# Macaron block on eight cores: eight buffers of x instead of five in the first FFN, and the transposes of the normalised tiles one tile later

## The chip, the cores and the metric

The kernel runs on all 8 cores of one Trainium2 chip. Each core computes one of the 8 sequences of the batch, with the same program and no exchange between cores. The metric is the device time of the slowest core, in microseconds (us).

## The reference, cut to what matters

Each sequence has 2048 tokens of 2048 values. One block is an FFN with quantised weights and activations at half weight, a gated recurrent layer, and the same FFN again; each reads the layer norm of its input and adds to it.

```
def ffn(x, weight):                       # weight 2048 x 2048, turned into -1, 0, 1
    alpha = max(mean(|weight|), 1e-8)
    w_q = clip(round(weight / alpha), -1, 1)
    beta = max(max(|x|, per token) / 127, 1e-8)
    x_q = clip(round(x / beta), -127, 127)
    return (x_q @ w_q.T) * alpha * beta

x = x + 0.5 * ffn(layernorm(x), weight)
x = x + attn(layernorm(x), ...)           # two projections, conv, gates, scan, output projection
x = x + 0.5 * ffn(layernorm(x), weight)
```

## The kernel before, in words

The program of each engine is written out by hand, and each engine runs its instructions in the order in which they are written. Engines wait for each other by semaphores. The change lies in the first stage, the first FFN, which works on 16 tiles of 128 tokens; everything after it (projections, gates, output projection, second FFN) is as it was.

What happens to a tile j of x in the first FFN:

- **GpSimd** (POOL) issues the load of x(j) into a buffer (`load_x`) and, when the tile is finished, the store to DRAM (`store_x`). There are five buffers, so x(j+5) takes the place of x(j) and waits for the store of tile j and for its normalised copy zn(j).
- **VectorE** (DVE) takes mean and variance (`moments`, L1442 and L1444), the largest absolute value (`largest`, L1449 to L1453), and writes the quantised tile xq (`quantise`, L1468).
- **ScalarE** (ACT) computes the reciprocal deviation (`rstd`, L1135), subtracts the mean (`center`, L1143) and scales (`scale`, L1149) between these.
- **SyncE** (SP) issues the DMA that turns xq into xqT (`turn_xq`, L522).
- **TensorE** (PE) multiplies xqT by the two halves of the weight: (j,0) and (j,1), 32 matmuls of 128x512 each (`ffn_mm`, L833). VectorE adds each half to x (`evacuate`, L1485), which frees the PSUM bank: three banks go round.
- The finished tile is normalised for the next layer: VectorE takes its mean (`mean`, L1575), ScalarE sums squares (`squares`, L1178) and writes the normalised tile zn (`normalise`, L1182 to L1185; there is one zn buffer), TensorE transposes it in 16 small matmuls (`flip_zn`, L902), and ScalarE copies the result into the activations Z of the projections (`zn_out`, L1192).

In the steady part TensorE runs tile j, then `flip_zn(j-1)`, then tile j+1. ScalarE's round for it is

```
squares(j - 1); rstd(j + 2); center(0, j + 2)
normalise(j - 1); scale(0, j + 2); zn_out(j - 1)
```

and VectorE's round is

```
evacuate(j - 1, 1); mean(j - 1); quantise(0, j + 1)
moments(0, j + 2); evacuate(j, 0); largest(0, j + 2)
```

At the start (tiles 0 to 2) the three tiles share each weight piece as it is quantised; in the rows below tile 3 is the first that runs by itself, and tiles 0 to 4 are the ones loaded before the stage's first stores.

Of the kernel before, what the change touches and what calls it, by code (L numbers as in the profile page):

```python
# [21 lines left out]
NX = (5, 7)  # L22
# [68 lines left out]
NPAIR = NTL // 2  # L91

# [158 lines left out]
def allocate(nc, E_, M, S):  # L251
# [10 lines left out]
    x1 = [at("x%d" % i, D, F32, 132 + 8 * i) for i in range(5)]  # L262
# [74 lines left out]
    def sems(name, n):  # L337
        return [sem("%s%d" % (name, i)) for i in range(n)]
# [17 lines left out]
    S.x_in = sems("x_in", NX[1])  # L356
    S.x_st = sems("x_st", NX[1])
# [124 lines left out]

def x_count(f, j):

    s = j % NX[f]
    earlier = len(range(s, NTL, NX[0])) if f == 1 and s < NX[0] else 0
    return 16 * (j // NX[f] + 1 + earlier)


def load_x(eng, M, S, f, j):  # L490
    src = M.xN if f == 0 else M.s_x2
    s = j % NX[f]
    if j >= NX[f]:
        eng.wait_ge(S.x_st[s], x_count(f, j - NX[f]))
        if f == 0:
            eng.wait_ge(S.zn_done, j - NX[f] + 1)
    if f == 1:
        wait_x2(eng, S, j)
    eng.dma_start(out=M.x[f][s][:], in_=src[rows(j), :]).then_inc(S.x_in[s], 16)


def store_x(eng, M, S, f, j):
    dst = M.s_x1 if f == 0 else M.OUT
    if f == 0:
# [3 lines left out]
    s = j % NX[f]  # L508
    eng.dma_start(out=dst[rows(j), :], in_=M.x[f][s][:]).then_inc(S.x_st[s], 16)


def sync_program(sp, M, S):
# [116 lines left out]
    s = 15 % NX[1]  # L629
# [17 lines left out]
def gpsimd_program(po, M, S):  # L647
# [14 lines left out]
    def add_bo(j):  # L662
        po.wait_ge(S.x_st[j % NX[0]], x_count(0, j))
        po.dma_start(out=M.s_x1[rows(j), :], in_=M.vbo.to_broadcast([128, D]),
                     accum_op=ALU.add).then_inc(S.bo_acc, 16)
# [164 lines left out]
def tensor_program(pe, M, S):  # L830
# [292 lines left out]
def scalar_program(a, M, S):  # L1123
# [48 lines left out]
    def squares(j):  # L1172
# [251 lines left out]
def vector_program(v, M, S):  # L1424
# [54 lines left out]
    def evacuate(j, h):  # L1479
# [3 lines left out]
        x = M.x[0][j % NX[0]]  # L1483
# [524 lines left out]
```

## Time and profile before

| what | us |
|---|---|
| median of 3 runs (1951.53 to 1954.57) | 1952.29 |
| the profiled execution's own time | 1957.48 |
| its span on the slowest core (core 0) | 1956.0 |
| spans of the 8 cores | 1926.1 to 1956.0 |

The span runs from the first to the last instruction of a core. The rows further down come from the profiled execution and from core 0, where no other core is named. Times in them are us from the start of the span.

### The profile page before, as it was taken

How to read it: one execution, taken by the hardware profiler on the slowest of the kernel's cores; microseconds unless marked ns; L12 is line 12 of the kernel's file. 1: busy time of each engine (PE TensorE's matmuls, PEld its weight loads, DVE VectorE, ACT ScalarE, POOL GpSimd, SP SyncE). 2: the span in 40 equal slices, each digit the busy share in tenths (PEclk: the TensorE clock that was granted, in tenths of full speed). 3: DMA queues.
4: the chain of work that ended last, by engine and by line, in shares of the span. 5: the costliest groups of instructions: out<-in, count | busy, mean ns of one | idle time of the engine just before them, and what ended most of it. 6: DMA issues, size and time to landing. Idle time of an engine off the chain costs nothing.

```text
span 1956.0 us, 23894 instructions; the slowest of 8 cores (1926.1 to 1956.0 us)
## 1 busy us (share of the span) xinstructions
PE 1824.8 (93%) x8582; PEld 830.8 (42%) x8582; DVE 1166.4 (60%) x1352; ACT 795.5 (41%) x734; POOL 178.1 (9%) x305
## 2 busy tenths in 40 slices
PE   0589999997999999989999999999995999999998
PEld 0234444443444444434444444444442444444443
DVE  6766662653227777756565665665654656675554
ACT  4678775221223333324656656566560000001110
POOL 2001101242111110000000000000010000000000
PEclk9999999998999999999999999999997999999999
DMA  9667545699876764454343443433378987658763
GB/s 301 211 167 206 171 140 141 117 182 175 138 131 115 133 131 86 127 125 89 80 107 69 93 82 72 91 71 75 77 174 211 220 190 225 192 143 253 225 186 119
DMA packets 144021, 285.58 MB, mean 146 GB/s; under 512 B 70176, under 2 KB 74400, under 8 KB 131616
## 3 DMA queue, kind: packets, MB, share of 16 engines
q0 software_dynamic: 37936, 183.00, 42.8%
q1 hardware_dynamic: 105968, 101.05, 17.9%
q8 instruction: 70, 1.15, 0.3%
q14 instruction: 47, 0.39, 0.1%
HBM read 240.49 MB, written 102.76 MB: 175 GB/s over the span
## 4 chain that ended last, share of the span: by engine, by line
PE 83%; DMA 8%; DVE 3%; ACT 2%; issue 2%; POOL 1%; another core or an unknown queue 0%; SPq 0%; DVEq 0%; ACTq 0%; POOLq 0%
PE pp L1073 28%; PE pp L995 20%; PE pp L1088 13%; PE pp L833 9%; PE pp L882 9%; DMA wf<-WfT 2%; DMA wo<-WO 2%; DMA w<-WP 2%; PE pp L947 1%; PE pp L1008 1%; DVE uacc L1721 1%; DMA u<-s_u 1%; PE pp L902 1%; DMA wr<-s_w 1%; DMA x<-xN 0%
## 5 line engine op out<-in xcount | busy, mean ns | idle before, releaser
L833 PE MATMUL pp<-wq,xqT 128*128 128x512 fp8e4 x1024 | 227.6, 384 | 3.6 <-ACT wq L1234 2.9
L995 PE MATMUL pp<-tz,ws 128*128 128x512 f16 x912 | 203.2, 379 | 2.7 <-DVE pp L1698 2.7
L1073 PE MATMUL pp<-u,wgt 128*128 128x512 bf16 x760 | 171.9, 382 | 3.1 <-ACT pp L1363 3.1
L1073 PE MATMUL pp<-u,gs 128*128 128x512 bf16 x760 | 171.8, 382 | 2.1 <-DVE pp L1865 2.1
L1073 PE MATMUL pp<-tu,gs 128*128 128x512 bf16 x760 | 170.2, 379 | 0.0
L1088 PE MATMUL pp<-wo,gatA 128*128 128x512 bf16 x640 | 141.5, 384 | 20.7 <-DMA wo<-WO 20.7
L833 PEld LDWEIGHTS pp<-wq,xqT 128*128 128x128 f16 x1024 | 100.2, 99 | 124.6 <-issue 9.9
L995 PE MATMUL pp<-z,wv 128*128 128x512 f16 x608 | 139.4, 383 | 12.9 <-DMA w<-WP 12.9
L1088 PE MATMUL pp<-wo,gatB 128*128 128x512 bf16 x640 | 138.6, 379 | 0.0
L995 PEld LDWEIGHTS pp<-tz,ws 128*128 128x128 bf16 x912 | 89.0, 98 | 110.7 <-issue 3.2
L1568 DVE SCALAR_TENSOR_TENSOR z<-pp,tok,z 128x1024 f32<-128x1024 f32 (+1 forms) x57 | 71.9, 1264 | 77.6 <-PE pp L882 77.6
L1721 DVE SCALAR_TENSOR_TENSOR uacc<-rin,vecs,uacc 128x2045 f32<-128x2045 f32 (+1 forms) x40 | 93.9, 2348 | 37.9 <-ACT uacc L1312 35.8
L882 PE MATMUL pp<-wr,S 128*128 128x512 fp8e4 x512 | 113.3, 379 | 1.5 <-DMA wr<-s_w 1.5
L1073 PEld LDWEIGHTS pp<-u,wgt 128*128 128x128 bf16 x760 | 74.6, 98 | 94.4 <-issue 6.0
L1073 PEld LDWEIGHTS pp<-u,gs 128*128 128x128 bf16 x760 | 74.6, 98 | 93.4 <-issue 4.7
L1073 PEld LDWEIGHTS pp<-tu,gs 128*128 128x128 bf16 x760 | 74.1, 98 | 90.2 <-issue 0.9
L1088 PEld LDWEIGHTS pp<-wo,gatA 128*128 128x128 bf16 x640 | 63.0, 99 | 98.8 <-issue 24.8
L1890 DVE TENSOR_TENSOR xs<-pp,xs 128x512 f32<-128x512 f32 x64 | 44.1, 690 | 99.5 <-PE pp L1088 93.9
L995 PEld LDWEIGHTS pp<-z,wv 128*128 128x128 bf16 x608 | 59.7, 98 | 86.6 <-issue 16.3
L1793 DVE TENSOR_TENSOR_SCAN gi<-ga,misc,gi 128x1024 f32<-128x1024 f32 x40 | 93.9, 2347 | 3.8 <-DVE gi L1787 3.8
L1088 PEld LDWEIGHTS pp<-wo,gatB 128*128 128x128 bf16 x640 | 62.5, 98 | 75.6
L1158 ACT ACTIVATE yy<-z,tok,tok 128x2048 f32<-128x2048 f32 x16 | 33.5, 2094 | 136.3 <-DVE xqq L1470 124.8
(174 smaller groups left out, 2493.4 us busy)
## 6 DMA issues: line engine op xcount, KB each, us to landing
wgt<-WG POOLq DMA_DIRECT2D x20, 960.0 KB, 11.3
x<-xN POOLq DMA_DIRECT2D x16, 1024.0 KB, 7.2
wf<-WfT POOLq DMA_DIRECT2D x16, 1024.0 KB, 34.9
s_x<-x POOLq DMA_DIRECT2D x16, 1024.0 KB, 5.5
s_x<-vbo POOLq DMA_DIRECT2D x16, 1024.0 KB, 19.2
xs<-s_x SPq DMA_DIRECT2D x64, 256.0 KB, 6.0
s_x<-xs SPq DMA_DIRECT2D x64, 256.0 KB, 3.9
z<-s_x POOLq DMA_DIRECT2D x16, 1024.0 KB, 6.6
```

Of the source, the lines that this page charges most:

```text
L833: return pe.matmul(p[:, q * 512:(q + 1) * 512], M.xqT[0][j % len(M.xqT[0])][:, c * 128:(c + 1) * 128], M.wqh[h][c][:, q * 512:(q + 1) * 51 ...
L882: mm = pe.matmul(slot[:, q * 512:(q + 1) * 512], left[:, o + c * 128:o + (c + 1) * 128], M.wr[2 * p + c // 4][:, w:w + 512], start=(fresh ...
L902: t = pe.transpose(M.ptr[3][:, c * 128:(c + 1) * 128], M.zn[:, c * 128:(c + 1) * 128], M.ident[:])
L947: mm = pe.matmul(M.pr[n][:, q * 512:(q + 1) * 512], w, M.Z[k][p][:, o:o + 512], start=(i == 0), stop=(i == KD - 1))
L995: mm = pe.matmul(slot[:, q * 512:(q + 1) * 512], left[:, o + c * 128:o + (c + 1) * 128], right[:, m:m + 512], start=(fresh and c == 0), st ...
L1073: mm = pe.matmul(slot[:, k:k + 512], left[:, o + c * 128:o + (c + 1) * 128], right, start=(fresh and c == 0), stop=(c == 9), skip_group_ch ...
L1088: mm = pe.matmul(M.pq[wo_slot(n)][:, (n % 2) * 512:(n % 2 + 1) * 512], M.gat[tb // 8][c][:, (tb % 8) * 128:(tb % 8 + 1) * 128], w, start=( ...
L1158: a.activation(out=M.y[1][:], in_=M.x[1][j % NX[1]][:], func=AF.Identity, scale=tok(M, NS2, j), bias=tok(M, NB2, j)).then_inc(S.v_done, 1)
L1568: v.scalar_tensor_tensor(out, slot[:, cols], tok(M, SC2, 2 * n + j), out, ALU.mult, ALU.add).then_inc(S.w_ev, 1)
L1721: then(v.scalar_tensor_tensor(uacc[:, d:], rin[:, 0:T - d], vcol(VCW, 20 * (3 - d) + b), uacc[:, d:], ALU.mult, ALU.add))
L1793: v.tensor_tensor_scan(M.gi[kh][:], M.ga[:], M.gi[kh][:], misc(M, HL if kh else ZERO), ALU.mult, ALU.add).then_inc(S.g_scan, 1)
L1890: v.tensor_tensor(M.xs[n % NXS][:], M.pq[wo_slot(n)][:, (n % 2) * 512:(n % 2 + 1) * 512], M.xs[n % NXS][:], ALU.add).then_inc(S.wo_ev, 1)
```

## The change

Three more buffers of x (slots 5, 6 and 7) are laid over memory that later holds the second half of the activations Z. Tiles 5, 6 and 7 are loaded there as soon as the weight pieces that lie in that memory are quantised. Tiles 8 to 12 take the slots of tiles 0 to 4, and tiles 13, 14 and 15 those of tiles 8, 9 and 10. `zn_out(8)` waits for the stores of tiles 5 to 7, because it writes over them.

`flip_zn` is called from inside `ffn_half`, at places that a table names: (tile, half, chunk after which it stands) -> the tile that is transposed. From tile 7 to tile 13 it transposes tile j-2 at the end of tile j, where before it transposed j-1. ScalarE's loop changes with it, and on VectorE `largest(0, 5)` moves ahead of `evacuate(3, 1)`.

```diff
-NX = (5, 7)
+NX = (8, 7)
+FLIPS = {(3, 0, 15): 0, (4, 0, 15): 1, (5, 0, 10): 2, (6, 0, 8): 3, (6, 1, 15): 4, (14, 0, 15): 12,
+         (14, 1, 15): 13, (15, 1, 15): 14}
+FLIPS.update({(j, 1, 15): j - 2 for j in range(7, 14)})
...
-    x1 = [at("x%d" % i, D, F32, 132 + 8 * i) for i in range(5)]
+    x1 = [at("x%d" % i, D, F32, kb) for i, kb in enumerate((132, 140, 148, 156, 164, 96, 104, 112))]
...
+def x_slot(f, j):
+
+    return j % 7 if f else j if j < 8 else (j - 8) % 5
...
+def x_before(f, j):
+
+    return j - NX[f] if f or j < 13 else j - 5
...
     if j >= NX[f]:
-        eng.wait_ge(S.x_st[s], x_count(f, j - NX[f]))
+        eng.wait_ge(S.x_st[s], x_count(f, x_before(f, j)))
         if f == 0:
-            eng.wait_ge(S.zn_done, j - NX[f] + 1)
+            eng.wait_ge(S.zn_done, x_before(f, j) + 1)
...
+    for j in (5, 6, 7):
+        po.wait_ge(S.wqd, 24 + j)
+        load_x(po, M, S, 0, j)
     for j in range(NTL):
         store_x(po, M, S, 0, j)
-        if j + NX[0] < NTL:
-            load_x(po, M, S, 0, j + NX[0])
+        if j < 5:
+            load_x(po, M, S, 0, j + 8)
+        elif 8 <= j < 11:
+            load_x(po, M, S, 0, j + 5)
...
-        mm.then_inc(S.mm_pair, 1)
+            if c == KD - 1:
+                mm.then_inc(S.mm_pair, 1)
+            if (j, h, c) in FLIPS:
+                flip_zn(FLIPS[j, h, c])
...
     for j in range(3, NTL):
-        ffn_half(j, 0)
-        if j == 3:
-            flip_zn(0)
-        if j == 4:
-            flip_zn(2)
-        ffn_half(j, 1)
-        flip_zn(1 if j == 3 else j - 1)
+        for h in range(2):
+            ffn_half(j, h)
...
     def zn_out(j):
+        if j == 8:
+            for i in (5, 6, 7):
+                a.wait_ge(S.x_st[i], x_count(0, i))
...
-    squares(1)
-    normalise(1)
-    rstd(5)
-    center(0, 5)
-    zn_out(1)
-    squares(2)
-    scale(0, 5)
-    normalise(2)
-    zn_out(2)
-    for j in range(4, NTL):
-        squares(j - 1)
-        if j + 2 < NTL:
-            rstd(j + 2)
-            center(0, j + 2)
-        normalise(j - 1)
-        if j + 2 < NTL:
-            scale(0, j + 2)
-        zn_out(j - 1)
+    for j in range(5, NTL):
+        rstd(j)
+        center(0, j)
+        squares(j - 4)
+        scale(0, j)
+        normalise(j - 4)
+        zn_out(j - 4)
+    for j in (12, 13, 14):
+        squares(j)
+        normalise(j)
+        zn_out(j)
```

On ScalarE, one round of the steady part before, in which tile 8 is centred and scaled (names count buffers: its buffer is x_110) and tile 5 (x_107) is normalised into zn:

```order
L1192 ACTIVATE z_122<-pp 128x8x128
L1178 ACTIVATE zsc,l_303<-x_107,l_303 128x2048
L1135 ACTIVATE sm_298<-sm_298,misc 128x1
L1136 ACTIVATE sm_298<-sm_298 128x1
L1143 ACTIVATE y<-x_110,sm_298 128x2048
L1182 ACTIVATE l_303<-l_303,misc 128x1
L1183 ACTIVATE l_303<-l_303 128x1
L1184 ACTIVATE l_303<-l_303 128x1
L1185 ACTIVATE zn<-x_107,l_303 128x2048
L1149 ACTIVATE y<-y,misc,sm_298 128x2048
```

The same engine in the changed program, one round of the steady part (tile 9, in x_108, is centred and scaled, and tile 5, in x_112, is normalised):

```order
L1213 ACTIVATE z_125<-pp 128x8x128
L1153 ACTIVATE sm_302<-sm_302,misc 128x1
L1154 ACTIVATE sm_302<-sm_302 128x1
L1161 ACTIVATE y<-x_108,sm_302 128x2048
L1196 ACTIVATE zsc,l_306<-x_112,l_306 128x2048
L1167 ACTIVATE y<-y,misc,sm_302 128x2048
L1200 ACTIVATE l_306<-l_306,misc 128x1
L1201 ACTIVATE l_306<-l_306 128x1
L1202 ACTIVATE l_306<-l_306 128x1
L1203 ACTIVATE zn<-x_112,l_306 128x2048
```

The scaling of the new tile (L1149, now L1167) stood behind the write of zn and stands ahead of it now; the tile that is normalised is four behind the one that is centred, where it was three behind. VectorE's round is the same as before in the steady part.

On GpSimd's queue, the start of the stage before (x_107 to x_111 are the five buffers):

```order
L654 DMA wv_128<-WP 128x2048 [waits wqd]
L509 DMA s_x<-x_107 128x2048 [waits ev_pair]
L499 DMA x_107<-xN 128x2048 [waits x_st0,zn_done]
L509 DMA s_x<-x_108 128x2048 [waits ev_pair]
L499 DMA x_108<-xN 128x2048 [waits x_st1,zn_done]
```

And the same place in the changed program (x_112 to x_114 are the three added buffers):

```order
L669 DMA wv_131<-WP 128x2048 [waits wqd]
L514 DMA x_112<-xN 128x2048 [waits wqd]
L514 DMA x_113<-xN 128x2048 [waits wqd]
L514 DMA x_114<-xN 128x2048 [waits wqd]
L524 DMA s_x<-x_107 128x2048 [waits ev_pair]
L514 DMA x_107<-xN 128x2048 [waits x_st0,zn_done]
```

Three loads now stand ahead of the first store, and each later load belongs to a tile three further on.

## Rows read from the trace of the kernel before

**Rows 1.** The page: span, and shares of the chain that ended last
```profile
span 1956.0 us, 23894 instructions; the slowest of 8 cores (1926.1 to 1956.0 us)
PE 83%; DMA 8%; DVE 3%; ACT 2%; issue 2%; POOL 1%; another core or an unknown queue 0%; SPq 0%; DVEq 0%; ACTq 0%; POOLq 0%
```

**Rows 2.** Chain that ended last, in order of time: start, us, what
```profile
160.05 13.97 PE pp L833 x64
174.02 0.89 PE pp L902 x16
174.92 13.81 PE pp L833 x64
...
321.09 0.89 PE pp L902 x16
```

**Rows 3.** TensorE's waits, 68 to 430 us: total, times, longest
```profile
PE pp L902 <- ACT zn L1185: 9.4, 3, 8.6
```

**Rows 4.** Timeline of TensorE, 118 to 175 us: start, us, idle before
```profile
123.20 1.05 PE L902 MATMUL pp<-ident,zn 128*128 128x128 f16 x16 [0.64 <-ACT zn L1185]
...
147.87 1.87 PE L902 MATMUL pp<-ident,zn 128*128 128x128 f16 x16 [8.58 <-ACT zn L1185]
```

**Rows 5.** Timelines of VectorE and GpSimd, same stretch
```profile
133.06 2.47 DVE L1442 BATCH_NORM_STATS2 bst<-x 128x6 f32<-128x512 f32 x4 [9.10 <-DMA x<-xN]
...
114.11 0.53 POOL L654 DMA_DIRECT2D wv<-WP  x1 [100.99 <-ACT wq L1234]
124.66 0.53 POOL L499 DMA_DIRECT2D x<-xN  x1 [7.09 <-DMA s_x<-x]
```

**Rows 6.** Timeline of ScalarE in one steady round
```profile
218.69 1.94 ACT L1192 ACTIVATE z<-pp 128x1024 f16<-128x1024 f16 x2 [0.69 <-PE pp L902]
220.51 2.00 ACT L1178 ACTIVATE zsc<-x,l 128x2048 bf16<-128x2048 f32 x1
224.49 2.00 ACT L1143 ACTIVATE y<-x,sm 128x2048 f32<-128x2048 f32 x1
226.40 0.28 ACT L1182 ACTIVATE l<-l,misc 128x1 f32<-128x1 f32 x1
227.45 2.09 ACT L1185 ACTIVATE zn<-x,l 128x2048 f16<-128x2048 f32 x1
230.62 2.09 ACT L1149 ACTIVATE y<-y,misc,sm 128x2048 f32<-128x2048 f32 x1 [1.07 <-DVE sm L1453]
```

**Rows 7.** The same round on VectorE, TensorE and GpSimd
```profile
221.04 2.47 DVE L1442 BATCH_NORM_STATS2 bst<-x 128x6 f32<-128x512 f32 x4
226.05 1.28 DVE L1485 SCALAR_TENSOR_TENSOR x<-pp,sm,x 128x1024 f32<-128x1024 f32 x1 [2.12 <-PE pp L833]
...
217.98 1.06 PE L902 MATMUL pp<-ident,zn 128*128 128x128 f16 x16
232.69 1.06 PE L902 MATMUL pp<-ident,zn 128*128 128x128 f16 x16
...
230.10 0.53 POOL L499 DMA_DIRECT2D x<-xN  x1 [8.86 <-ACT zn L1185]
```

**Rows 8.** Loads of x, 100 to 320 us, from issue to landing
```profile
DMA to landing us min/median/max: 5.4/5.9/8.9
```

**Rows 9.** Turning of xq by DMA, one each: tile 5 on cores 0 and 7
```profile
DMA to landing us min/median/max: 11.5/11.5/11.5
...
DMA to landing us min/median/max: 19.9/19.9/19.9
```

**Rows 10.** Timeline of TensorE, later stages: matmuls behind a wait
```profile
817.26 3.61 PE L995 MATMUL pp<-tz,ws 128*128 128x512 f16 x16 [2.72 <-DVE pp L1698]
883.50 6.16 PE L1073 MATMUL pp<-u,wgt 128*128 128x512 bf16 x20 [3.12 <-ACT pp L1363]
474.03 5.54 PE L995 MATMUL pp<-z,wv 128*128 128x512 f16 x16 [11.04 <-DMA w<-WP]
```

**Rows 11.** Windows: busy time by engine, granted clock, DMA share, GB/s
```profile
885.00:890.00 5.00, 5.00 (x19) 2.05 (x18) 4.83 (x6) 0.19 (x1) 0.00 (x0) 0.74 0.31 108
```

More of the change, by code:

```diff
@@ L355, in allocate @@
     S.wq_st = sem("wq_st")
-    S.x_in = sems("x_in", NX[1])
-    S.x_st = sems("x_st", NX[1])
+    S.x_in = sems("x_in", NX[0])
+    S.x_st = sems("x_st", NX[0])
     S.last_st = sem("last_st")
@@ L480, in wf_half @@
     return M.wf[c][:, half(h)]
+def x_slot(f, j):
+    return j % 7 if f else j if j < 8 else (j - 8) % 5
 def x_count(f, j):
-    s = j % NX[f]
-    earlier = len(range(s, NTL, NX[0])) if f == 1 and s < NX[0] else 0
-    return 16 * (j // NX[f] + 1 + earlier)
+    s = x_slot(f, j)
+    earlier = sum(x_slot(0, i) == s for i in range(NTL)) if f else 0
+    return 16 * (sum(x_slot(f, i) == s for i in range(j + 1)) + earlier)
+def x_before(f, j):
+    return j - NX[f] if f or j < 13 else j - 5
 def load_x(eng, M, S, f, j):
     src = M.xN if f == 0 else M.s_x2
-    s = j % NX[f]
+    s = x_slot(f, j)
     if j >= NX[f]:
-        eng.wait_ge(S.x_st[s], x_count(f, j - NX[f]))
+        eng.wait_ge(S.x_st[s], x_count(f, x_before(f, j)))
         if f == 0:
-            eng.wait_ge(S.zn_done, j - NX[f] + 1)
+            eng.wait_ge(S.zn_done, x_before(f, j) + 1)
     if f == 1:
@@ L507, in store_x @@
         eng.wait_ge(S.w_ev, max(wino_done(j // 2, p) for p in ((P7, P4) if j % 2 else (P2, P3))))
-    s = j % NX[f]
+    s = x_slot(f, j)
     eng.dma_start(out=dst[rows(j), :], in_=M.x[f][s][:]).then_inc(S.x_st[s], 16)
@@ L628, in sync_program @@
         turn_xq(1, j)
-    s = 15 % NX[1]
+    s = x_slot(1, 15)
     for k, (a, b) in enumerate(((1024, 2048), (0, 512), (512, 1024))):
@@ L662, in add_bo @@
     def add_bo(j):
-        po.wait_ge(S.x_st[j % NX[0]], x_count(0, j))
+        po.wait_ge(S.x_st[x_slot(0, j)], x_count(0, j))
         po.dma_start(out=M.s_x1[rows(j), :], in_=M.vbo.to_broadcast([128, D]),
@@ L687, in load_w4 @@
             po.wait_ge(S.zn_done, NTL)
-            po.wait_ge(S.x_st[0], x_count(0, 15))
-            po.wait_ge(S.x_st[1], x_count(0, 11))
+            po.wait_ge(S.x_st[0], x_count(0, 13))
+            po.wait_ge(S.x_st[1], x_count(0, 14))
         if c >= 2:
@@ L1142, in center @@
             a.wait_ge(S.xq_done, g)
-        a.activation(out=M.y[f][:], in_=M.x[f][j % NX[f]][:], func=AF.Identity, scale=-1.0,
+        a.activation(out=M.y[f][:], in_=M.x[f][x_slot(f, j)][:], func=AF.Identity, scale=-1.0,
                      bias=mv(M, g, MEAN)).then_inc(S.y_done, 1)
@@ L1154, in spread @@
         a.wait_ge(S.tk_done, j // 4 + 1)
-        a.wait_ge(S.x_in[j % NX[1]], x_count(1, j))
+        a.wait_ge(S.x_in[x_slot(1, j)], x_count(1, j))
         if j:
             a.wait_ge(S.xq_done, 16 + j)
-        a.activation(out=M.y[1][:], in_=M.x[1][j % NX[1]][:], func=AF.Identity, scale=tok(M, NS2, j),
+        a.activation(out=M.y[1][:], in_=M.x[1][x_slot(1, j)][:], func=AF.Identity, scale=tok(M, NS2, j),
                      bias=tok(M, NB2, j)).then_inc(S.v_done, 1)
@@ L1177, in squares @@
             a.wait_ge(S.tz_pe, 2 * j)
-        then(a.activation(out=M.zsc[:], in_=M.x[0][j % NX[0]][:], func=AF.Square, bias=l2(j, NEGM),
+        then(a.activation(out=M.zsc[:], in_=M.x[0][x_slot(0, j)][:], func=AF.Square, bias=l2(j, NEGM),
                           accum_out=l2(j, SSQ)))
@@ L1184, in normalise @@
         then(a.activation(out=l2(j, NB), in_=l2(j, NEGM), func=AF.Identity, scale=l2(j, RS2)))
-        a.activation(out=M.zn[:], in_=M.x[0][j % NX[0]][:], func=AF.Identity, scale=l2(j, RS2),
+        a.activation(out=M.zn[:], in_=M.x[0][x_slot(0, j)][:], func=AF.Identity, scale=l2(j, RS2),
                      bias=l2(j, NB)).then_inc(S.zn_done, 1)
     def zn_out(j):
+        if j == 8:
+            for i in (5, 6, 7):
+                a.wait_ge(S.x_st[i], x_count(0, i))
         for q in range(2):
@@ L1263, in left_out @@
         if e == 0:
-            a.wait_ge(S.x_st[4], x_count(0, 14))
+            a.wait_ge(S.x_st[4], x_count(0, 12))
         elif 4 <= e < 36:
@@ L1438, in moments @@
         g = 16 * f + j
-        s = j % NX[f]
+        s = x_slot(f, j)
         v.wait_ge(S.x_in[s], x_count(f, j))
@@ L1482, in evacuate @@
         v.wait_ge(S.mm_pair, ffn_seq(j, h) + 1)
-        x = M.x[0][j % NX[0]]
+        x = M.x[0][x_slot(0, j)]
         p = M.pp[ffn_bank(j, h)]
@@ L1647, in vector_program @@
     moments(0, 5)
+    largest(0, 5)
     evacuate(3, 1)
     mean(3)
-    largest(0, 5)
     moments(0, 6)
```

## The prediction

> **What bounds the kernel now.** The page first: of the chain that ended last, 83% is TensorE's own work in a span of 1956.0 us [rows 1]. So an edit pays or costs only where it makes TensorE idle. The chain in order of time then shows the first FFN: from 160.05 us the 64 matmuls of tile 5 and the 16 transposes behind them, then 13.81 us of matmuls and 0.89 of transposes for each tile, with no gap, until the transposes behind tile 15 at 321.09 [rows 2]. One tile is 14.7 us. TensorE's waits in this stage say what is left to gain: 9.4 us for zn, of which 8.6 is one wait [rows 3]. The timeline puts it at 147.87, ahead of `flip_zn(2)` [rows 4]. Its origin is on VectorE: 9.10 us of idle until x(5) has landed at 133 [rows 5], because that load was issued at 124.66, behind the landing of tile 0's store. Late moments make the centring late, and ScalarE's order puts zn(2) behind it.
>
> **What the change removes.** The loads of x(5) to x(7) now stand behind the load of wv at 114.11, at about 114.6, 115.2 and 115.7. A load takes 5.9 us to land, 8.9 at worst [rows 8]; with the others in flight I put x(5) at 121 to 125. VectorE is free for it at about 124, since its last work ahead of the 9.10 us ends there. Then:
>
> - `moments(5)` ends at 127.0 to 127.4, `rstd` and `center` (2.5 us) at 129.9, `largest(5)` (3.4) at 133.3, `scale` (2.0) at 135.4, `normalise(1)` (3.14: from 226.40 to 227.45 + 2.09 [rows 6]) at 138.5; the transposes of tile 1 can begin 0.26 later, at 138.8.
> - TensorE: tile 3's second half starts at 123.20 + 0.89 = 124.1, tile 4's first half at 131.0, and it ends at 138.1. The transposes of tile 1 wait 0.7. Tile 4's second half ends at 146.6, where tile 5 can begin; before it was 160.05. **Gain 13.4.**
> - Only two of the four transposed tiles that lay ahead of tile 5 are done by then. **Cost 2 x 0.89 = 1.8.**
> - Tile 5 also needs its turned xq. `quantise(5)` comes behind `moments(6)` at about 139.1. Turning tile 5 took 11.5 us on core 0 and 19.9 on core 7, beside loads and stores of x [rows 9]. Core 0's price gives 150.6, 4.0 late; a price up to 7.4 gives nothing, since tile 5 can't begin ahead of 146.6. I take half of 4.0 and 0.5 for the clock: **cost 2.5, between 0 and 5.5.**
>
> On the rule for this price: the row shows 11.5 us with a load and a store beside it. The Trainium skill, "DMA: Bandwidth & Descriptors", section "Issuing engines are not separate DMA queues", says that transfers issued by SyncE, ScalarE and GpSimd run on the same 16 engines and interleave. By it the price of core 0 would hold here too, since x(8) and the store of tile 1 are in flight at 139, and the sum would end 2 us higher; by a turning that the loads leave alone it would end 2.5 us lower.
>
> **What the change adds: a wait in each steady round.** From tile 6 on ScalarE does `scale(j)` ahead of `normalise(j-4)`. In the steady round before, zn is written by 227.45 + 2.09 = 229.54, and TensorE wants it at 232.69: 3.1 us of slack [rows 6, 7]. `scale` starts at 230.62 only, since it waits for `largest`, which stands on VectorE behind the evacuation at 226.05 (TensorE's half mark) [rows 6, 7]. Now zn stands behind `scale`: 230.62 + 2.0 + 3.14 + 0.26 = 236.0. TensorE reaches the transposes at 232.69 and **waits 3.3 us**. This doesn't run in: the half mark comes 8.07 us after the transposes begin (217.98 to 226.05), and from it 10.0 us of VectorE and ScalarE follow, so a round is 18.0 us and not 14.7 for as long as the order holds. That tile j-4 was finished long ago does not help, as ScalarE takes it up only then. It holds for the transposes of tiles 4 to 11: 8 x 3.3 = **26.4**.
>
> **The clock.** Behind a wait of 3.12 us, 20 matmuls took 6.16 us, where 20 x 0.216 + 0.16 = 4.48 is the full pace: 1.7 more, with a granted clock of 0.74 just behind, between the levels of 1.2 and 2.4 GHz [rows 10, 11]. Behind 2.72 us, 16 took 3.61, which is the full pace: nothing [rows 10]. Behind 8.58 us, two tiles' transposes and 32 matmuls took 160.05 - 147.87 = 12.2 in place of 8.7: 3.3 and a small wait [rows 2, 4]. For 3.3 us the nearest row is 3.12; the loss falls ahead of the half mark, so it adds in full. 8 x 1.6 = **13, between 0 and 8 x 2.5 = 20.**
>
> **The last loads.** x(13) waits for zn(8), now written in the round behind tile 10: with T the end of tile 10's matmuls, zn at T + 3.05, issue 0.56 later (as 229.54 to 230.10 [rows 7]), landing 5.9 later at T + 9.5, `moments` to T + 12.4, `center` to T + 14.9. With x there in time, `largest` would start at T + 3.3 + 8.1 + 1.2 + 1.6 = T + 14.2. So 0.7 late, three times (x(13) to x(15)): **cost 2**; 2.4 each, 7, if the clock doesn't fall. Tiles 12 and 13 are transposed at tile 14's halves, where ScalarE needs 8.1 us a tile against 7.8: **0.6**. `zn_out(8)` waits for stores that were issued three rounds earlier: nothing. The weights for the projections, w21, w22 and wv, wait for the last turned xq, which still comes a tile before the end: nothing.
>
> **Sum.** -13.4 + 1.8 + 2.5 + 26.4 + 13 + 2 + 0.6 = **+33 us**. On the profiled execution's own 1957.5 (its span is 1956.0) that is 1990; the median of the runs shown is 5.2 below it, so **1985**. About 0.2% (4 us) is what a measurement of this kernel can tell from no change.
>
> **The rivals.**
>
> - *The same, and the clock stays* (0.15). For it: the 2.72 us row. Against: the 3.12 us row is nearer to 3.3. -13.4 + 1.8 + 2 + 26.4 + 7 + 0.6 = +24: 1976.
> - *Absorbed later* (0.1). TensorE idles 11.04 us at 463 to 474, for a weight load [rows 10]. If that load hung on work of the first FFN, a longer stage would shorten the wait: 33 - 11 = +22, 1974. Against: the load belongs to a round that starts behind the stage, so it moves with it.
> - *The DMAs crowd the start* (0.1). Three loads, the store and the turning of tile 4 go out within 6 us. If tile 5's turning takes 19.9 us on the slowest core, it lands at 159, 12 late in place of 2: +43, 1995. That x(5) comes no earlier, so the change doesn't do what it says, is in this case: without the 11 of net gain, +44.
> - *Faster* (0.05): the wait isn't there, because ScalarE gets to zn in time. It decides at 3.3 us: were `largest(j)` done that much earlier, ahead of the half mark's evacuation, only the start would count: -13.4 + 1.8 + 2 = -10, and 1942. For it: x is there earlier, so its moments could be. Against: VectorE's order keeps `largest` behind the evacuation, and this doesn't depend on when x lands.
> - *About the same* (0.03): half of the rounds escape: within 4 us of 1952.
>
> **How the numbers follow.** The likeliest case, waits of about 3.3 us with a clock that mostly falls, has 0.57 and its own range of 1976 to 1995. The first two rivals reach down to 1969 with their bounds (+15 is the sum with every bound low: -13.4 + 1.8 + 26.4 + 0.6), the third up to 1999 and beyond. 1968 to 1999 leaves out the faster case, no change and the top of the third, some 0.15. Slower by over 0.2%: 0.57 + 0.15 + 0.1 + 0.1 = 0.92; within 0.2%: 0.03; faster: 0.05.
>
> **What the profile after would show.** The wait of 8.58 us gone, and tile 5's matmuls at 147 to 151. Then a wait of TensorE for zn ahead of each of the eight transposed tiles 4 to 11, 3.3 us each and 26 in all, the round 18 to 20 us, and low windows of granted clock in most rounds. On VectorE waits for x at tiles 13 to 15 only. The projections start some 33 us later than before. The prediction is wrong if TensorE has no waits for zn in tiles 7 to 13 (`largest` would then have ended before the half mark's evacuation), or if the projections start later by this much and the end doesn't.

## The result, and the profile after

The changed kernel takes 2006.28 us (median of 4 runs, 2004.35 to 2014.36), beside 1953.43 us for the kernel before on the same chip (4 runs, 1951.53 to 1965.84): a ratio of 1.0262, 95% interval 1.0224 to 1.0301. It is **slower by 2.6%, 53 us**. Forecast were 1985 us, within 1968 to 1999: the sign was right, and the time lies above the range.

The page of the changed kernel, as [rows 1]; its profiled execution took 2008.03 us:

```profile
span 2006.5 us, 23894 instructions; the slowest of 8 cores (1981.2 to 2006.5 us)
...
PE 76%; DMA 10%; DVE 6%; ACT 4%; issue 2%; POOL 1%; another core or an unknown queue 0%; DVEq 0%; SPq 0%; ACTq 0%; POOLq 0%
```

TensorE's own share of the chain fell from 83% to 76%; DMA, VectorE and ScalarE took it. TensorE's waits in the stage, 68 to 480 us, as [rows 3] (what waits, what it waits for: total, times, longest):

```profile
PE pp L925 <- ACT zn L1203: 46.3, 10, 17.6
PE pp L853 <- DMA xqT<-xq: 6.1, 1, 6.1
```

9.4 us of waiting for zn became 46.3. TensorE's timeline, as [rows 2, 4] (start, us busy, idle before it in brackets; L925 transposes a normalised tile, L853 multiplies):

```profile
139.18 8.50 PE L853 MATMUL pp<-wq,xqT 128*128 128x512 fp8e4 x32 [6.05 <-DMA xqT<-xq]
...
148.40 11.82 PE L853 MATMUL pp<-wq,xqT 128*128 128x512 fp8e4 x54
...
189.86 1.86 PE L925 MATMUL pp<-ident,zn 128*128 128x128 f16 x16 [3.52 <-ACT zn L1203]
191.52 14.86 PE L853 MATMUL pp<-wq,xqT 128*128 128x512 fp8e4 x64
209.61 1.21 PE L925 MATMUL pp<-ident,zn 128*128 128x128 f16 x16 [3.23 <-ACT zn L1203]
210.61 15.55 PE L853 MATMUL pp<-wq,xqT 128*128 128x512 fp8e4 x64
229.32 1.05 PE L925 MATMUL pp<-ident,zn 128*128 128x128 f16 x16 [3.17 <-ACT zn L1203]
230.22 13.98 PE L853 MATMUL pp<-wq,xqT 128*128 128x512 fp8e4 x64
247.36 1.39 PE L925 MATMUL pp<-ident,zn 128*128 128x128 f16 x16 [3.17 <-ACT zn L1203]
...
267.07 1.05 PE L925 MATMUL pp<-ident,zn 128*128 128x128 f16 x16 [3.17 <-ACT zn L1203]
...
301.21 1.86 PE L925 MATMUL pp<-ident,zn 128*128 128x128 f16 x16 [17.59 <-ACT zn L1203]
...
323.21 1.87 PE L925 MATMUL pp<-ident,zn 128*128 128x128 f16 x16 [4.85 <-ACT zn L1203]
...
345.40 1.87 PE L925 MATMUL pp<-ident,zn 128*128 128x128 f16 x16 [5.78 <-ACT zn L1203]
```

Three things are to be seen. The wait of 8.6 us at 148 is gone, but a new one of 6.05 us, for the turned xq of tile 4, stands ahead of it. Behind tiles 6 to 10 TensorE waits 3.2 to 3.5 us. Behind tile 11 it waits 17.59 us and behind tiles 12 and 13 about 5 each, where the forecast had about 4 each (3.3 for the order and 0.7 for the late x). The granted clock (the number before the last two) is low behind the wait at 209.61 and full behind the equal wait at 229.32:

```profile
211.00:213.00 2.00, 2.00 (x6) 0.76 (x5) 1.06 (x4) 1.91 (x5) 0.00 (x0) 0.50 0.99 333
230.00:232.00 2.00, 2.00 (x16) 1.06 (x14) 1.84 (x5) 1.96 (x3) 0.00 (x0) 1.00 0.99 352
```

0.50 is 1.2 GHz, 1.00 is 2.4. One round on VectorE and ScalarE, as [rows 6, 7]:

```profile
237.39 1.28 DVE L1499 SCALAR_TENSOR_TENSOR x<-pp,sm,x 128x1024 f32<-128x1024 f32 x1 [5.45 <-PE pp L853]
238.60 2.28 DVE L1463 TENSOR_REDUCE sm<-y 128x1 f32<-128x2048 f32 x1
...
241.96 2.09 ACT L1167 ACTIVATE y<-y,misc,sm 128x2048 f32<-128x2048 f32 x1 [5.46 <-DVE sm L1467]
...
245.01 2.10 ACT L1203 ACTIVATE zn<-x,l 128x2048 f16<-128x2048 f32 x1
```

The chain runs as forecast: half mark, evacuation at 237.39, `largest` at 238.60, `scale` at 241.96, zn ready at 247.11 (245.01 + 2.10), transposes at 247.36. From the half mark that is 10.0 us.

The wait of 17.59 us starts at the load of x(13). Timelines of GpSimd, SyncE and VectorE, and the landings of what was issued at 267:

```profile
267.39 0.53 POOL L514 DMA_DIRECT2D x<-xN  x1 [38.14 <-ACT zn L1203]
...
267.01 2.24 SPq L537 DMA_TRANSPOSE xqT<-xq  x1
...
286.88 2.47 DVE L1456 BATCH_NORM_STATS2 bst<-x 128x6 f32<-128x512 f32 x4 [20.00 <-DMA x<-xN]
...
x<-xN POOLq DMA_DIRECT2D x1, 1024.0 KB, 19.4
s_x<-x POOLq DMA_DIRECT2D x1, 1024.0 KB, 21.5
xqT<-xq SPq DMA_TRANSPOSE x1, 22.7
```

The load lands after 19.4 us where [rows 8] had 5.9, and VectorE idles 20.00 us for it. On all eight cores this load is issued 0.38 us behind the turning of tile 12 and takes 16.7 to 19.4 us, and the turning 18.3 to 22.7. x(14) and x(15), issued 1.7 to 2.2 us behind a turning, take 7.2 to 8.6.

Over the cores' median, the stage from the first small matmul to the first of the projections grew from 254.0 to 309.2 us, by 55.2; what follows it takes 1614.6 and 1618.4. So the whole loss lies in this stage, and each run below is read by the length of this stage and, where it has enough executions, by its time.

One core of the kernel before stands apart: on core 7 the stage takes 264.5 us, beside 252.6 to 255.0 on the others. SyncE and GpSimd there, and TensorE behind them:

```profile
148.60 3.91 SPq L522 DMA_TRANSPOSE xqT<-xq  x1
...
148.96 0.53 POOL L499 DMA_DIRECT2D x<-xN  x1 [11.05 <-ACT zn L1185]
...
168.72 1.86 PE L833 MATMUL pp<-wq,xqT 128*128 128x512 fp8e4 x4 [7.99 <-DMA xqT<-xq]
```

This is the turning of tile 5 of [rows 9], 19.9 us. A load (of x(7)) is issued 0.36 us behind it and takes 16.5 us, and TensorE waits 7.99 us for the turning. On core 0 the load is issued 0.17 us ahead of the turning and they take 7.3 and 11.5. So the slow pair was to be seen once in the kernel before, ahead of any change.

### The profile page after: what moved, and what is told of

Its sections match the earlier page's. It is cut to its first block, busy times and chain, and to the rows that moved or that the text cites. A ratio compares the mean times of both kernels' runs of the same rounds, so it can differ in the third digit from the quotient of the medians.

```text
span 2006.5 us, 23894 instructions; the slowest of 8 cores (1981.2 to 2006.5 us)
## 1 busy us (share of the span) xinstructions
PE 1838.2 (92%) x8582; PEld 836.8 (42%) x8582; DVE 1166.9 (58%) x1352; ACT 795.4 (40%) x734; POOL 174.2 (9%) x305
## 4 chain that ended last, share of the span: by engine, by line
PE 76%; DMA 10%; DVE 6%; ACT 4%; issue 2%; POOL 1%; another core or an unknown queue 0%; DVEq 0%; SPq 0%; ACTq 0%; POOLq 0%
PE pp L1091 27%; PE pp L1013 20%; PE pp L1106 13%; PE pp L905 9%; PE pp L853 5%; DMA wf<-WfT 2%; DMA x<-xN 2%; DMA wo<-WO 2%; DMA w<-WP 2%; PE pp L965 1%; DVE sm L1463 1%; ACT zn L1203 1%; ACT y L1167 1%; DVE tu L1839 1%; DMA xqT<-xq 1%
## 5 line engine op out<-in xcount | busy, mean ns | idle before, releaser
L853 PE MATMUL pp<-wq,xqT 128*128 128x512 fp8e4 x1024 | 236.7, 394 | 9.5 <-DMA xqT<-xq 6.1
L853 PEld LDWEIGHTS pp<-wq,xqT 128*128 128x128 f16 x1024 | 102.9, 101 | 137.0 <-issue 27.9
L1013 PE MATMUL pp<-z,wv 128*128 128x512 f16 x608 | 142.0, 388 | 11.8 <-DMA w<-WP 11.8
L1013 PEld LDWEIGHTS pp<-z,wv 128*128 128x128 bf16 x608 | 60.5, 100 | 87.4 <-issue 18.8
L1499 DVE SCALAR_TENSOR_TENSOR x<-pp,sm,x 128x1024 f32<-128x1024 f32 x32 | 41.0, 1282 | 88.8 <-PE pp L853 88.0
## 6 DMA issues: line engine op xcount, KB each, us to landing
s_x<-vbo POOLq DMA_DIRECT2D x16, 1024.0 KB, 15.8
```

Source lines behind the costliest of these rows:

```text
L853: return pe.matmul(p[:, q * 512:(q + 1) * 512], M.xqT[0][j % len(M.xqT[0])][:, c * 128:(c + 1) * 128], M.wqh[h][c][:, q * 512:(q + 1) * 51 ...
L1013: mm = pe.matmul(slot[:, q * 512:(q + 1) * 512], left[:, o + c * 128:o + (c + 1) * 128], right[:, m:m + 512], start=(fresh and c == 0), st ...
L1499: v.scalar_tensor_tensor(x[:, half(h)], p[:], mv(M, j, SC), x[:, half(h)], ALU.mult, ALU.add, accum_out=l2(j, SUM0 + h)).then_inc(S.ev_pai ...
```

## The experiments

**The order on ScalarE.**

```diff
-        scale(0, j)
         normalise(j - 4)
+        scale(0, j)
```

> The changed kernel with one edit: on ScalarE normalise(j-4) stands ahead of scale(j) again. Theory A (the order on ScalarE makes TensorE wait 3.2 us in each round, and the late zn(8) makes the load of x(13) start together with the turning of tile 12 and the store of tile 9): all waits of 3.2 to 3.5 us behind tiles 6 to 10 go, zn is written some 5 us earlier, x(13)'s load moves off the turning, and its wait of 17.6 us shrinks below 5. Sum: 5 x 3.3 + about 6 of clock + 15 to 25 at tiles 11 to 13, so 1955 to 1970, 36 to 51 us under the changed kernel. Rival B (the one late zn tile and not ScalarE's order causes the loss at tiles 11 to 13): the small waits go, the waits at tiles 11 to 13 (17.6, 4.9, 5.8) stay, and the time is 1980 to 1988.

Measured: ratio to the kernel before 1.0009 (0.9984 to 1.0034), the stage 262.3 us. TensorE's waits in it on core 0, 68 to 400 us:

```profile
PE pp L925 <- ACT zn L1203: 9.2, 5, 3.0
PE pp L853 <- DMA xqT<-xq: 5.6, 2, 5.3
```

One swap gives back 46.9 of the 55.2 us: that much of the loss comes with `scale` standing ahead of `normalise`. The 8.3 us of the stage that are left do not show in the time. The wait of 17.6 us is gone as well (2.92 in its place on core 0), so it too hangs on this order: the load of x(13) now goes out at 243, over 3 us away from any turning, and lands in 7.1 us.

**The load behind the turning.**

```diff
         elif 8 <= j < 11:
+            po.wait_ge(S.xq_turned, turned(0, j + 4))
             load_x(po, M, S, 0, j + 5)
```

> The changed kernel with one edit: GpSimd waits for the turned xq of tiles 12, 13, 14 before it issues the loads of x(13), x(14), x(15). It tells why x(13) took 19.4 us to land. Theory A (load, store and turning started within 1 us of each other and held each other up): the turning of tile 12 lands in 5 to 9 us in place of 22.7, the load is issued 5 to 9 us later and lands in 6 to 9: the wait at tile 11 is 10 to 14 us in place of 17.6, and as the loads of x(14), x(15) are hardly delayed the whole is 0 to 6 us under the changed kernel. Rival C (that load is slow by itself, whatever runs beside it): it still takes about 19 us from a later issue, the wait at tile 11 is 23 to 27 us, and the time is 6 to 10 us above the changed kernel.

Measured: 1.0249 (1.0189 to 1.0309), the stage 307.1 us. The turning alone lands in 4.3 us and the load behind it in 7.2 (core 2) to 9.3 (core 7). The waits on core 2 become 11.68, 8.38 and 7.33 in place of about 17.6, 5 and 6: the sum stays, since each load now starts a turning later. It shows that both land sooner when they don't meet, not what the meeting costs.

**Buffers alone.** The kernel before with eight buffers and the three loads at the start; transposes and orders as before. 

> One part of the change alone: eight buffers of x and early loads of x(5) to x(7), with the transposes, ScalarE's order and VectorE's order of the kernel before. If the early loads remove the wait of 8.6 us for x(5) and the transposes stay in time: 5 to 12 us under the kernel before, 1941 to 1948, with no wait for zn behind tile 5. If the burst of three loads holds up the turning of tile 4, as in the changed kernel (17 us, TensorE waits 6): the gain is 0 to 5 us, 1948 to 1953. If the load of x(13) is as slow here (it stands in another place relative to the turning) there is a wait at tile 10 or 11.

Measured: 0.9988 (0.9959 to 1.0016), the stage 251.0 us. The wait of 8.6 us is gone; a wait of 4.25 for the turning of tile 4 (16.5 us to land) and one of 2.65 for zn have come. 3 us of the 13.4 forecast for the start are left, and none can be told in the time.

**The store ahead of the load.**

```diff
-        elif 8 <= j < 11:
-            load_x(po, M, S, 0, j + 5)
+        elif 9 <= j < 12:
+            load_x(po, M, S, 0, j + 4)
```

> The changed kernel with one edit: on GpSimd's queue the stores of tiles 9, 10, 11 stand ahead of the loads of x(13), x(14), x(15), so store 9 goes out at the end of tile 9, and only the load and the turning of tile 12 start together. If the store is what holds the load up: landing in 6 to 10 us in place of 19.4, the wait at tile 11 is 4 to 8 us in place of 17.6, time 10 to 14 us under the changed kernel. If the turning and the load alone hold each other up: landing 14 to 20 us, 0 to 5 us under the changed kernel.

Measured: 1.0262 (1.0213 to 1.0311), the stage 307.6 us; load 15.7 to 18.9 us, turning 17.7 to 22.2. The edit only changed which tile's store is meant: another store still follows the load 0.52 us later. Inconclusive on the store.

**The swap, with x(6) and x(7) loaded behind the turning of tile 4.**

```diff
+        if j == 0:
+            po.wait_ge(S.xq_turned, turned(0, 4))
+            po.wait_ge(S.wqd, 31)
+            load_x(po, M, S, 0, 6)
+            load_x(po, M, S, 0, 7)
```

> The kernel with normalise ahead of scale again (the first experiment), and with only x(5) loaded in the burst: x(6) and x(7) are issued when tile 4's xq has been turned. Theory A (the three loads hold up the turning of tile 4: 16 to 17 us in place of 6): the turning lands in 6 to 8 us, TensorE's wait of 3 to 6 us ahead of tile 4 goes with its 1 to 2 us of low clock, and the time falls by 4 to 8 us, to 0.2 to 0.4% under the kernel before. Rival: the wait at tile 4 only moves to tile 5 or 6, whose x comes later now: no change against the first experiment, within 0.2% of the kernel before.

Measured: 1.0028 (1.0011 to 1.0045), the stage 259.0 us. The turning of tile 4 takes 10.5 to 11.5 us and TensorE waits at most 0.64 for it, but a wait of 1.57 (core 0) to 4.3 us appears at 146 to 151 for tile 5's. The wait moved on.

**The same spread with the buffers alone.** 

> Buffers alone (transposes and the orders of ScalarE and VectorE as before), with x(6) and x(7) issued when tile 4's xq has been turned. Theory A: no wait for the turning ahead of tile 4 (4.4 us with the burst), but the wait then shows for zn(2), up to 4 us, which the late turning had covered: 0 to 4 us under buffers alone with the burst, 0.1 to 0.4% under the kernel before. Rival: no difference that can be measured against the kernel before, since the gain at the start is lost in later waits for weights.

Measured: 0.9998 (0.9979 to 1.0016). The stage is the shortest, 248.8 us, 5.2 under before, and the time doesn't show it. That the stage's gain is lost behind it, where TensorE waits 0 to 13 us for weights in all the kernels, is possible and not shown.

**The next store held until the load has landed.**

```diff
             load_x(po, M, S, 0, j + 5)
+            po.wait_ge(S.x_in[x_slot(0, j + 5)], x_count(0, j + 5))
```

> The changed kernel with one edit: GpSimd holds the next store back until x(13) (x(14), x(15)) has landed, so that only the load and the turning of tile 12 are in flight together. If the load and the turning alone hold each other up, the load still takes 14 to 20 us and the wait at tile 11 stays at 14 to 18 us. If it takes the store as a third, the load lands in 6 to 9 us and that wait falls to 4 to 8 us, 10 to 14 us under the changed kernel.

Measured: 1.0244 (1.0212 to 1.0276). The load of x(13) takes 14.5 to 18.5 us, the turning 15.5 to 18.6. Load and turning stall without a store.

**`largest` ahead of the half mark's evacuation**, the point from which the rival "faster" was to decide.

```diff
-        evacuate(j, 0)
         if j + 2 < NTL:
             largest(0, j + 2)
+        evacuate(j, 0)
```

> The changed kernel with one edit: in VectorE's steady round largest(j+2) stands ahead of evacuate(j, 0), and not behind it. If the chain from the half mark's evacuation over largest, scale and normalise sets the waits of 3.2 us, then scale starts 0.9 to 1.5 us earlier, the waits behind tiles 6 to 10 fall to 0 to 2.7 us, their low clock mostly goes, and the time is 8 to 15 us under the changed kernel. If the waits have another cause (ScalarE is busy, or zn waits for its transposes), they stay at 3.2 us and the time stays within 3 us of the changed kernel.

Measured: 1.0169 (1.0133 to 1.0204), the stage 288.6 us, 20.6 shorter. TensorE on core 0:

```profile
187.16 1.05 PE L925 MATMUL pp<-ident,zn 128*128 128x128 f16 x16 [3.31 <-ACT zn L1203]
220.92 1.05 PE L925 MATMUL pp<-ident,zn 128*128 128x128 f16 x16 [2.51 <-ACT zn L1203]
254.69 1.05 PE L925 MATMUL pp<-ident,zn 128*128 128x128 f16 x16 [2.50 <-ACT zn L1203]
276.52 1.87 PE L925 MATMUL pp<-ident,zn 128*128 128x128 f16 x16 [6.96 <-ACT zn L1203]
```

Of the five waits behind tiles 6 to 10 two are gone, two are 2.5 us and the first is 3.31; the transposes behind them run at full pace (1.05 us). Together they are 8.3 us in place of 16.3 on this core. So the chain from the half mark over `largest` is the one that sets the rounds. Another 8 of the 20.6 us are at tiles 11 to 13 (20.3 in place of 28.6): the load of x(13) is now issued 0.28 us ahead of the turning and lands in 7.1 us.

**Load and turning together in every round of the kernel before.**

```diff
         if j + NX[0] < NTL:
+            po.wait_ge(S.xq_done, j + 4)
             load_x(po, M, S, 0, j + NX[0])
```

> The kernel before with one edit: GpSimd issues each load of x(j+5) only when xq of tile j+3 is written, which is when SyncE starts to turn it, so that in every steady round a load and a turning start within 1 us, and the next store follows at once. Theory A (a load and a turning that start together hold each other up): from tile 6 on loads take 14 to 20 us to land in place of 5 to 6, turnings 15 to 20 in place of 6.6. The loads are issued some 6 us later and would then land 6 + 10 us later, which the 19 us of slack of a load nearly cover: 0 to 40 us slower, by how often it does not. Rival (the 19.4 us of x(13) have to do with that one place: five cores or more reading at once behind a pause, or the first load behind 77 us without one): loads land in 6 to 9 us, turnings in 7 to 11, and the time is that of the kernel before.

Measured: loads of 7.5 to 9.1 us and turnings of 6.6 to 10.6, no stall in any of 72 pairs; the stage is 253.2 us. (Only the trace of this run is read, not its time.) My theory, that the two stall when started together, fell. In 68 of the pairs the load was issued 0.53 to 0.56 us behind the turning, in the changed kernel 0.38.

**The turning behind the load.**

```diff
+        if j in (12, 13, 14):
+            sp.wait_ge(S.x_in[x_slot(0, j + 1)], x_count(0, j + 1))
         turn_xq(0, j)
```

> The changed kernel, in which the turning of tiles 12, 13 and 14 waits until the x tile loaded beside it (x(13), x(14), x(15)) has landed: the opposite order of the run in which the load waited for the turning. Both theories that are left (the two transfers stall when the load's packets meet the turning part-way; or something else of this place slows the load) expect of the first: load alone about 7 us, turning behind it 4.3 us. Since VectorE waits for the load and not for the turning, the wait at tile 11 should be some 4.3 us shorter than with the turning first (12 us), about 8 us, and those at tiles 12 and 13 some 4 each: 12 us less in the whole than in the changed kernel, ratio to before about 1.020. If the load is slow here whatever runs beside it, it still lands in 15 us or more and the ratio stays at 1.025.

Measured: the load lands in 7.0 us, the turning behind it in 4.8 (core 0); the waits there are 6.84, 4.86 and 5.45, together 17.2 in place of 28.2. The stage is 296.5 us, 12.7 shorter. The ratio is 1.0233 (1.0178 to 1.0288), an interval too wide to tell these 12.7 us from nothing.

**The load 2 us later.**

```diff
+            po.wait_ge(S.zn_done, j + 1)
+            for i in range(6):
...
+                po.memset(M.mv2[:], 0.0).then_inc(S.gate, 1)
+            po.wait_ge(S.gate, 6 * (j - 7))
             load_x(po, M, S, 0, j + 5)
```

> The changed kernel, in which GpSimd writes a small unused tile six times in a row (about 0.4 us each by the identity's two steps at 1.1 and 1.5 us, so 2.4 us) between the end of its wait for zn and the load of x(13), x(14) and x(15). The load of x(13) is then issued about 2.8 us behind the turning of tile 12 instead of 0.4. Theory of the meeting: a load whose packets arrive when the turning's are nearly through does not stall (as in the kernel before with both together, where the first packets of the load came when about 80% of the turning's were through; in the changed kernel they came at about half); so x(13) lands in about 8 us, the turning in 5 to 8, and the wait at tile 11 falls from 17.6 to about 9 us. Theory of the place: the load still takes 15 us or more and the wait becomes 20 us.

Measured: 1.0257 (1.0229 to 1.0286), which does not tell it from the changed kernel; the stage is 300.8 us, 8.4 shorter. SyncE, GpSimd and landings on core 7:

```profile
260.15 2.02 SPq L538 DMA_TRANSPOSE xqT<-xq  x1
...
262.11 0.54 POOL L515 DMA_DIRECT2D x<-xN  x1 [0.70 <-POOL mv__311 L731]
...
x<-xN POOLq DMA_DIRECT2D x1, 1024.0 KB, 7.6
...
xqT<-xq SPq DMA_TRANSPOSE x1, 4.3
```

The same load of the same tile lands in 7.3 to 8.9 us when it starts 1.96 us behind the turning, and the wait at tile 11 falls to between 7.1 and 10.3 (eight cores). So the place is not slow; the meeting is.

**The load ahead, in the kernel before.** SyncE's wait in this edit, which was to hold the turning until the load is out, counted one tile too few. So the turning was still issued 0.55 us ahead: it repeats the run with both together, and says nothing new. This run and the four behind it are read by their traces alone. 

> The kernel before, in which every load of x(5) to x(15) waits for the quantised tile as in the run with both together, but the turning of tiles 6 to 14 is issued behind the load, when GpSimd has written a small unused tile after issuing it: the turning is some 0.5 to 1 us behind the load instead of 0.56 us ahead. The first packets of the load came 2.6 to 3.6 us after its issue and those of the turning 1.1 us after its own, so they now meet when the turning is in its first half. Theory of the meeting: load and turning land in 15 us or more in most rounds, and TensorE comes to wait in each. Theory of the place: both stay within 10 us, as with the turning ahead (7.7 and 8.7).

Measured: in the 69 pairs at 0.53 to 0.56 us the load takes 7.5 to 9.4 us, the turning 8.6 to 11.3.

**The load about 0.4 us later.** As the run with six writes, with one. 

> The changed kernel, in which GpSimd writes the small unused tile once (not six times) ahead of the loads of x(13), x(14) and x(15): the load of x(13) comes about 0.9 us later (0.14 for the write and 0.70 until the load follows, by the run with six), some 1.2 us behind the turning of tile 12 in place of 0.38. If the distance between the two decides and the stall needs the load's packets in the turning's first half, it lands in 8 us as with 2.05 us more. If any meeting of the two at this place is slow unless the turning is nearly through, it still takes 12 us or more.

Measured: the load is issued 0.75 us behind the turning (not 1.2: it came only 0.37 later) and lands in 8.5 to 9.8 us, the turning in 9.9 to 11.4. The wait at tile 11 is 7.1 to 9.8 us (eight cores) where it was 16.6 to 18.8: 0.37 us of delay take 8 to 9 us of waiting away. The stage is 300.5 us.

**The turning released by the load's own zn.**

```diff
+        if j in (12, 13, 14):
+            sp.wait_ge(S.zn_done, j - 3)
         turn_xq(0, j)
```

> The changed kernel, in which the turnings of tiles 12, 13 and 14 wait for the same zn as the loads of x(13), x(14) and x(15), so that both are issued at once. If the distance decides by how far the turning is through when the load comes, the load meets it earlier still and lands in 17 us or more, and the wait at tile 11 stays at 16 to 18 us. If the stall is narrow, or belongs to the order in which the two queues are started, it lands in 8 to 10 us and the wait falls to about 8.

SyncE still came first, by 0.37 to 0.40 us, so this is the changed kernel's distance, now at three tiles. Core 0:

```profile
263.68 34.26 SPq L537 DMA_TRANSPOSE xqT<-xq  x2
...
264.06 0.54 POOL L514 DMA_DIRECT2D x<-xN  x1 [39.81 <-ACT zn L1205]
```

All 24 pairs (three on each core) stall: loads of 14.8 to 19.0 us, turnings of 15.4 to 23.7. On core 0 TensorE waits 17.56, 12.97 and 13.42 us, and the stage is 323.4 us, 14.2 longer than in the changed kernel.

**The same distance in the kernel before.** The wait on the quantised tile moved behind the load's two other waits.

```diff
             eng.wait_ge(S.zn_done, j - NX[f] + 1)
+            eng.wait_ge(S.xq_done, j - 1)
```

> The kernel before, in which each load of x(5) to x(15) waits for the quantised tile whose turning starts then, as in the run with both together, but as the last of its waits and no longer the first, so that the load is issued some 0.38 us behind the turning (as where both wait for zn) and not 0.56. If the distance alone decides, load and turning take 15 to 20 us in most rounds, here too, and TensorE waits in them. If it is something of the changed kernel's place, they stay at 8 and 9 us.

Two rounds on core 1, SyncE and GpSimd, each with the landings behind it:

```profile
170.20 3.39 SPq L523 DMA_TRANSPOSE xqT<-xq  x1
...
170.62 0.53 POOL L500 DMA_DIRECT2D x<-xN  x1 [19.31 <-DVE xq L1469]
...
x<-xN POOLq DMA_DIRECT2D x1, 1024.0 KB, 19.3
...
xqT<-xq SPq DMA_TRANSPOSE x1, 20.0
...
191.70 2.16 SPq L523 DMA_TRANSPOSE xqT<-xq  x1
...
192.93 0.53 POOL L500 DMA_DIRECT2D x<-xN  x1 [20.88 <-DMA s_x<-x]
...
x<-xN POOLq DMA_DIRECT2D x1, 1024.0 KB, 8.5
...
xqT<-xq SPq DMA_TRANSPOSE x1, 7.6
```

0.42 us apart they take 19.3 and 20.0 us; in the next round a store holds the load back, they are 1.23 apart, and take 8.5 and 7.6. All 42 pairs at 0.41 to 0.43 us stall, all 30 further apart don't. The stage is 283.9 us, against 253.2 with some 0.14 us more between the two. So the distance decides in either kernel whether this band is slow. How slow goes by the core too: in these 42 pairs the load takes 15.7 to 19.4 us on cores 1, 3, 5 and 7 and 11.5 to 16.5 on cores 0, 2, 4 and 6. No run here shows why.

**The load really ahead.** The same edit with the count put right. 

> The kernel before, in which the turning of tiles 6 to 13 waits until GpSimd has written a small unused tile behind the issue of the load of x(j+2): the load is really ahead now, by 0.5 to 1 us. By the distance theory the load's first packets (2.6 us after its issue) meet the turning's (1.1 us after its own) in their first half: 15 us or more for both. If only a narrow distance is bad, 8 to 10 us.

Measured: the load 0.84 us ahead takes 6.5 to 9.2 us in 64 pairs, the turning 10.0 to 12.9. No stall: the theory that any meeting in the turning's first half stalls fell too. The bad band of distances is narrow:

| load behind turning | pairs, from | load lands, us | turning lands, us |
|---|---|---|---|
| -0.84 | 64, load ahead | 6.5 to 9.2 | 10.0 to 12.9 |
| -0.28 | 8, `largest` first | 6.7 to 8.6 | 12.1 to 14.0 |
| 0.36 | 1, kernel before as it is, core 7 | 16.5 | 19.9 |
| 0.38 | 8, changed kernel, tile 12 | 16.7 to 19.4 | 18.3 to 22.7 |
| 0.38 | 16, store first and store held | 14.5 to 18.9 | 15.5 to 22.2 |
| 0.37 to 0.40 | 24, turning on the load's zn | 14.8 to 19.0 | 15.4 to 23.7 |
| 0.41 to 0.43 | 42, kernel before, near | 11.5 to 19.4 | 12.8 to 20.7 |
| 0.45 | 2, store held, x(15) on cores 6 and 7 | 9.3 and 17.1 | 10.0 and 17.7 |
| 0.50 to 0.51 | 8, `largest` first | 7.8 to 15.8 | 8.4 to 16.0 |
| 0.53 to 0.56 | 68, kernel before, together | 7.5 to 9.1 | 8.4 to 10.6 |
| 0.71 | 8, changed kernel, near 190 us | 8.2 to 9.1 | 8.9 to 10.0 |
| 0.75 to 0.76 | 8, load 0.4 us later | 8.5 to 9.8 | 9.9 to 11.4 |
| 1.96 | 8, load later | 7.3 to 8.9 | 4.3 to 4.4 |

At 0.50 us the band has its edge, and again the core decides: the pairs on cores 1, 3, 5 and 7 stall (loads of 12.4 to 15.8 us), those on cores 0, 2, 4 and 6 don't (7.8 to 8.5).

## Why the prediction missed the size

By its own steps, on core 7 of the changed kernel:

- **The wait in each round**: 3.3 us forecast by the chain from the half mark. The five of tiles 6 to 10 sum to 16.3 us against 16.5. Right, and the two orders (the swap on ScalarE, `largest` first) confirm the chain. It was to hold for eight tiles; at the last three it is hidden in the longer waits.
- **The clock**: 1.6 a round forecast. Four of the five small waits cost 1.65 to 1.68 us (from 189.86 to 206.38, say, where the next wait begins: 16.52 us of transposes and matmuls against 0.89 and 13.98 at full pace) and one nothing, 6.7 in all against 8. Behind tiles 11 to 13 it is 6.2 against 4.8. Right.
- **The start**: tile 5 was to begin 10.9 us earlier (13.4 less 2.5). Before it began 92.2 us behind the stage's first small matmul (160.05 less 67.89), after 85.6: 6.6 earlier, 4.3 short. The sum priced the late turning of tile 5; the three loads delayed that of tile 4, to 17.0 us, and TensorE waits 6.05 us for it. The mechanism was named, at the wrong tile.
- **"The last loads"**, the step that failed: 2 us forecast for x(13) to x(15) with a landing of 5.9 us each. The distance between the load of x(13) and a turning was nowhere in the step. Measured at tiles 11 to 13: 17.59 + 4.85 + 5.78 = 28.2 us of waiting, 18.3 over the 9.9 already in the rounds' term. By the run with the turning behind the load (17.2 us of waiting), 11.0 of it is the stall of load and turning. Of the 7.3 that remain, 2 were forecast and 3.3 are three landings of 7.0 in place of 5.9; the last 2.0 I have not traced.
- **The weights behind the stage**: nothing forecast; what follows the stage changed by 3.8 us, within the 0 to 13 us that TensorE waits there.

The sum with what was measured: 33 + 4.3 (start) + 16.3 (last loads) - 1.3 + 1.4 (clock) - 0.4 (tile 14's halves: 0.17 us of waiting where 0.6 was forecast) = 53.3, against 55.2 for the stage and 52.9 for the time. A wait of 1.21 us for zn at 161.43, which no step had, is part of the rest. Of the rivals, "the DMAs crowd the start" named the right kind of cause: 1995 at tile 5's turning. It took its 19.9 us from [rows 9] as what crowding costs; that row is the stall at 0.36 us, and the 11.5 beside it a pair outside the band. It did not ask the same question where the loads come back, at tile 8's zn. That load lost its old place, 8.9 us behind a turning (issued at 221.25 on core 0 of the kernel before, the load of [rows 7] at 230.10), and the new one was priced with the median landing of the old.

The rule that I weighed, the Trainium skill, "DMA: Bandwidth & Descriptors", section "Issuing engines are not separate DMA queues", says that transfers of SyncE and GpSimd run on the same 16 engines and interleave. By it a load and a turning together would take about their sum, an estimate of 7.0 + 4.8 = 11.8 us from the run with the turning behind the load; the traces agree roughly outside the band (in the table no landing above 14.0 us at 0.53 us and more or with the load ahead), and at 0.36 to 0.43 us they show up to 23.7.

## What to carry to other kernels

When an edit moves a wait or an operation on one engine, price the chain that now leads to the bottleneck from the mark where that chain starts, and not from the data's age: here it gave 3.3 us a round within 0.3. Then ask of each transfer that the edit moves what is issued beside it now; a median landing time belongs to the old neighbours. When one core of the trace before shows a landing almost twice as long as another's, as 19.9 us beside 11.5 here, find out what is different there before the number goes into a range. Where two queues are released by the same event, look at the landings of each pair and shift one by half a microsecond before redesigning anything.

## What the runs showed of the hardware

Two transfers of different queues, a 1 MB load issued by GpSimd and a 0.5 MB DMA transpose by SyncE, take 6.5 to 10 and 4.3 to 14 us beside each other in the pairs of the table at 0.53 us and more or with the load ahead, and 11.5 to 19.4 and 12.8 to 23.7 in all 91 pairs in which the load is issued 0.36 to 0.43 us behind the turning. In the first part of the stall few packets start, and each takes long. The queues on core 7 of the changed kernel at 270 to 272 us (q0 is GpSimd's, q1 SyncE's; packets, MB, time of these packets as a share of 16 engines), then those of the run with the load 0.76 us behind, core 7, at 272 to 274:

```profile
q0 software_dynamic: 17, 0.14, 213.7%
q1 hardware_dynamic: 8, 0.00, 8.6%
```

```profile
q0 software_dynamic: 113, 0.81, 98.5%
q1 hardware_dynamic: 19, 0.00, 0.5%
```

17 packets of the load's queue start against 113 in the same 2 us, and by the shares one takes 4.0 us (213.7% of 16 x 2 us, over 17) against 0.28. What holds them is not shown by any run here, nor why odd and even cores differ.

And waits of TensorE of 3.17 to 3.52 us were followed by 1.2 GHz in four of the five rounds behind tiles 6 to 10 on core 7 and by 2.4 in one (behind 3.17 us at 229.32); behind 2.5 us the transposes ran at full pace.
